# A state-space mixer with routed experts: the mixer's opening worked off between the expert groups

## The diff under test

- Everything runs in one block. Each engine reads `halve` after its share of expert groups 0 to 3 (`BEFORE_CHOICE = 4`, for VectorE after the adds of groups 0 and 1), and the branch for whole chunks takes the other groups along as functions (`turn`, `products`, `evacuate`, `store`, `fetch`, `add`, `gather`).
- In that branch groups 4 to 9 run alone. From group 10 on the first steps of the mixer stand between the groups on TensorE, ScalarE and VectorE; some stand behind the last group.
- The mixer no longer waits at its head for the stored rows. `early_in` waits for its first inputs, and `experts_done` stands on each engine ahead of the first use of a buffer that lies where the expert stage's buffers lie; buffers are declared in another order for it.
- The transposed rows of the experts use one PSUM pair (`e_T = pst[1]`) in place of two.
- In `pick` the intermediate is stored with the expert outermost. The last two of the four stores of the transposed tokens are issued behind the mixer's weights and behind the transposes of group 1.
- The branch for half chunks gets the same groups without interleaving.

```diff
-            e_T = [pst[0], pst[1]]
+            DT_LOADED = 64 + 16 * (XN_BUFS + 2 * 5)
+            e_T = pst[1]
+            BEFORE_CHOICE, GROUPS_IN = 4, SLOT_TILES // GROUP
...
# pick
-                        step(nc.vector.tensor_tensor(f1[:, part], logits[:, part], over(t64[0][:, part, None], *shape), ALU.is_equal))
-                        step(nc.vector.tensor_tensor(f1[:, part], f1[:, part], over(k("first")[:, None, :], *shape), ALU.mult))
-                        step(nc.vector.tensor_reduce(t64[2][:, part], f1[:, part], AX_X, ALU.max))
-                        step(nc.vector.tensor_tensor(hot_of[n].rearrange("p e t -> p t e"), f1[:, part], over(t64[2][:, part, None], *shape), ALU.is_equal))
+                    step(nc.vector.tensor_tensor(found[n], logits[:, part].rearrange("p t e -> p e t"), over(t64[0][:, None, part], *shape), ALU.is_equal))
+                    step(nc.vector.tensor_tensor(found[n], found[n], over(k("first")[:, :, None], *shape), ALU.mult))
+                    step(nc.vector.tensor_reduce(t64[2][:, part], found[n].rearrange("p e t -> p t e"), AX_X, ALU.max))
+                    step(nc.vector.tensor_tensor(hot_of[n], found[n], over(t64[2][:, None, part], *shape), ALU.is_equal))
...
# sync_prepare
+                put_turned(0)
+                put_turned(1)
+                sp.dma_start(lam_flat, rows[0:1, 2 * HEADS:].broadcast_to([P, 2 * HEADS * NBLK])).then_inc(lam_in, 16)
+                for dst, src in ((col[:, :], cols), (wl2[:, :], w_lora2), (wl2s[:, :], w_lora2s), (wout[:, :, :], w_out),
+                                 (win[:, :, :], w_in), (wl1[:, :, :], w_lora1)):
+                    sp.dma_start(dst, src).then_inc(weights_in, 16)
+
+                sp.wait_ge(e_turned[1], 1)
+                put_turned(2)
+                put_turned(3)
...
# tensor_prepare
+                def turn(g):
+                    i, b = divmod(g, 2)
+                    after(pe, e_evac[1 - b], i + b)
+                    for t in range(GROUP):
+                        pe.wait_ge(e_loaded[b][t], 16 * (i + 1))
                         for kt in range(KT):
+                            last = nc.tensor.transpose(e_T[:, kt, t * P:(t + 1) * P], e_in[b][:, t, kt * P:(kt + 1) * P], ident)
+                    last.then_inc(e_turned[b], 1)
...
+            def chosen(eng):
+                eng.wait_ge(dv, ROUTE_READ)
+                return eng.value_load(halve[0:1, 0:1], min_val=0, max_val=1)
+
+            def early_in(eng):
+                eng.wait_ge(dt_stored, DT_LOADED)
+
+            def experts_done(eng):
+                for b in range(2):
+                    eng.wait_ge(e_stored[b], 16 * E_HALF)
+
+            def rows_added(eng):
+                for b in range(2):
+                    eng.wait_ge(e_added[b], GROUP * E_HALF)
...
# tensor_mixer
-                nc.tensor.matmul(bank_y, ident, cst[:, 0:PAIRS * P], start=True, stop=True).then_inc(s["opened"], 1)
-                pe.wait_ge(m_zero, 2)
-                nc.tensor.matmul(bank_u[:, 0:PAIRS * HEADDIM], ident, state_in[0][:, :, :].rearrange("p q d -> p (q d)"), start=True, stop=True)
+                def group(g):
+                    turn(g)
+                    products(g - 1)
+
+                for n in range(BEFORE_CHOICE, 10):
+                    group(n)
+                early_in(pe)
+                group(10)
                 front_x(0, 0)
                 front_x(0, 1)
+                group(11)
                 front_x(0, 2)
+                group(12)
                 front_x(0, 3)
+                group(13)
                 front_x(0, 4)
                 front_theta(0)
+                group(14)
                 front_z_a(0)
+                group(15)
                 front_theta(1)
+                group(16)
                 front_z_b(0)
+                group(17)
+                products(GROUPS_IN - 1)
                 front_x(2, 0)
+                front_x(2, 1)
                 front_turn(0, 0)
-                front_x(2, 1)
                 front_x(2, 2)
+                rows_added(pe)
+                nc.tensor.matmul(bank_y, ident, cst[:, 0:PAIRS * P], start=True, stop=True).then_inc(s["opened"], 1)
                 front_x(2, 3)
                 front_x(2, 4)
                 front_turn(0, 1)
                 back_turn(0, 0)
+                pe.wait_ge(m_zero, 2)
+                nc.tensor.matmul(bank_u[:, 0:PAIRS * HEADDIM], ident, state_in[0][:, :, :].rearrange("p q d -> p (q d)"), start=True, stop=True)
...
# scalar_mixer
                 act.wait_ge(m_ready, 1)
-                for b in range(2):
-                    act.wait_ge(e_stored[b], 16 * E_HALF)
+                evacuate(10)
                 front_x(0, 0)
+                store(8)
                 front_x(0, 1)
+                group(11)
                 front_x(0, 2)
+                group(12)
                 front_x(0, 3)
+                group(13)
                 front_x(0, 4)
+                group(14)
+                front_lambda(0)
                 front_z(0, 0)
-                front_lambda(0)
+                group(15)
                 front_silu(0)
                 front_round(0)
                 front_exp(0)
+                group(16)
                 front_trig(0)
+                group(17)
...
# vector_mixer
-                for b in range(2):
-                    dve.wait_ge(e_stored[b], 16 * E_HALF)
-                nc.vector.memset(state_in[0][:, :, :], 0.0).then_inc(m_zero, 1)
-                nc.vector.memset(bank_s[:, :, :], 0.0).then_inc(m_zero, 1)
-                dve.wait_ge(m_zero, 2)
-                front_conv(0, 0, 6)
-                front_conv(0, 6, 10)
+                for n in range(BEFORE_CHOICE - 2, 10):
+                    fetch(n)
+                    add(n)
+                early_in(dve)
+                front_conv(0, 0, 2)
+                fetch(10, 0, 2)
+                front_conv(0, 2, 4)
+                fetch(10, 2, 4)
+                front_conv(0, 4, 6)
+                add(10)
+                fetch(11)
+                front_conv(0, 6, 7)
+                add(11)
...
                 front_cin(0)
+                fetch(17, 2, 4)
                 front_cin_sum(0)
+                add(17)
+                nc.vector.memset(bank_s[:, :, :], 0.0).then_inc(m_zero, 1)
                 front_bup(0)
                 front_cown(0)
                 front_cown_sum(0)
                 front_lamdt(1)
+                front_decay(1)
                 front_conv(2, 0, 6)
-                front_decay(1)
+                experts_done(dve)
...
# gpsimd_mixer
+                for n in range(BEFORE_CHOICE, 9):
+                    gather(n)
+                early_in(pool)
                 nc.gpsimd.memset(zero_dec[:, :], 0.0).then_inc(m_ready, 1)
+                for n in range(9, GROUPS_IN):
+                    gather(n)
+                experts_done(pool)
                 back_gather(0, 0)
```

More of the change, by code:

```diff
@@ new lines, in sync_prepare, with put, quad, put_turned @@
+            def sync_prepare(sp):
+                def put(g, b):
+                    sp.wait_ge(a_norm, g + 1)
+                    sp.wait_ge(a_half, g + 1)
+                    sp.dma_start(xn_d[bass.ds(g * GT, GT), :].rearrange("(t p) d -> p t d", p=P), a_xn[b]).then_inc(a_put[b], 16)
+                def quad(i):
+                    for b in range(AHEAD):
+                        g = AHEAD * i + b
+                        if not (isinstance(i, int) and i == 0):
+                            put(g - AHEAD, b)
+                        sp.dma_start(a_in[b], x[bass.ds(g * GT, GT), :].rearrange("(t p) d -> p t d", p=P)).then_inc(a_loaded[b], 16)
+                        if isinstance(i, int) and g == 0:
+                            for dst, src in ((cst[:, 0:FIRST_CONSTS], const[:, 0:FIRST_CONSTS]), (wsm[:, :, :], w_small),
+                                             (rowc[:, 0:HEADS], rows[0:1, 0:HEADS].broadcast_to([P, HEADS])),
+                                             (rowc[:, HEADS:], rows[0:1, HEADS:2 * HEADS].broadcast_to([P, HEADS]))):
+                                sp.dma_start(dst, src).then_inc(consts_in, 16)
+                        if g == AHEAD - 1:
+                            sp.dma_start(cst[:, FIRST_CONSTS:], const[:, FIRST_CONSTS:]).then_inc(rest_in, 16)
+                quads(sp, quad)
+                for b in range(AHEAD):
+                    put(GROUPS - AHEAD + b, b)
+                    if b == 1:
+                        sp.dma_start(ids, ids_d).then_inc(ids_in, 16)
+                sp.dma_start(w8, w_exp).then_inc(r_ew, 16)
+                sp.dma_start(b8, b_exp.rearrange("e d -> (e d)")[None, :].broadcast_to([P, EXPERTS * D_MODEL]).rearrange("p (e d) -> p e d", e=EXPERTS)).then_inc(r_ew, 16)
+                def put_turned(n):
+                    part = slice(n * (TOKENS // 4), (n + 1) * (TOKENS // 4))
+                    sp.wait_ge(a_evac, (n + 1) * (GROUPS // 4))
```

(202 more changed lines are left out.)

714 lines of the change are left out of this document (287 added, 427 removed).

## What the kernel has to compute

```python
x = L0_attn_x                                   # (8, 1024, 256) f32, 8192 tokens
xn = layernorm(x)
out = x + mixer(xn) + experts(xn)

def experts(xn):                                # 8 experts of 256 x 256
    logits = xt @ router_w + router_b
    gate, idx = max(softmax(logits)), argmax(softmax(logits))
    out_all = einsum('th,ehd->ted', xt, expert_w) + expert_b
    return gate * out_all[t, idx[t]]

def mixer(x):                                   # 512 inner channels, 8 heads of 64, 32 complex states
    zxbcdt = x @ in_proj_w.T                    # z, xBC, dt
    dt = softplus(dt + dt_bias)
    xBC = silu(causal_conv4(xBC))               # x_ssm, B, C
    theta = clip(theta_base + tanh(x @ theta_w1) @ theta_w2, -pi/2, pi/2)
    log_z = complex(-(lambda_base + eta * theta**2) * dt, theta * dt)
    y = scan over time, in chunks of 64, of exp(cumsum(log_z)), B, C, x_ssm * dt
    y = y + x_ssm * D
    g = y * silu(z)
    g = g * rsqrt(mean(g * g) + 1e-5) * norm_w
    return g @ out_proj_w.T
```

## Baseline

| | before |
| --- | --- |
| time, median of 3 runs | 1066.67 us (1065.23 to 1069.63) |
| profiled execution | 1063.3 us, its span 1061.5 us |
| TensorE busy | 945.8 us, 89% |
| VectorE busy | 908.5 us, 86% |
| ScalarE busy | 846.8 us, 80% |
| GpSimd busy | 405.7 us, 38% |
| mean granted TensorE clock | 0.962 of full speed |

### Profiler output for the unedited kernel

One profiled execution on the slowest core, in us unless ns is written; L12 is line 12 of the kernel. 1 busy time (PEld: TensorE's weight loads), 2 busy tenths in 40 slices (PEclk: granted clock), 3 DMA queues, 4 the chain that ended last, 5 costly groups with the idle time before them and its releaser, 6 DMA issues. The chain is left out here.

```text
span 1061.5 us, 26995 instructions
## 1 busy us (share of the span) xinstructions
PE 945.8 (89%) x9730; PEld 775.7 (73%) x9730; DVE 908.5 (86%) x1377; ACT 846.8 (80%) x1723; POOL 405.7 (38%) x347
## 2 busy tenths in 40 slices
PE   4983898876799999999999999999999999999895
PEld 2532666554688888788888888888888888888774
DVE  5878322259999999999999999999999999999961
ACT  4963221139889999999999999999999999999972
POOL 1313566300223324434343344434444444344432
PEclk9996899987999999999999999999999999999998
DMA  7999666615365766657575666766665757665652
GB/s 251 319 319 400 195 179 184 159 50 153 119 176 153 189 179 164 179 160 202 153 211 147 207 153 182 191 177 188 171 179 161 204 156 206 158 197 150 186 165 52
DMA packets 146080, 194.33 MB, mean 183 GB/s; under 512 B 16871, under 2 KB 106087, under 8 KB 144536
## 3 DMA queue, kind: packets, MB, share of 16 engines
q1 hardware_dynamic: 110744, 147.18, 42.2%
q0 software_dynamic: 24672, 34.36, 17.2%
q10 hardware_dynamic: 10528, 11.01, 3.0%
HBM read 76.49 MB, written 40.63 MB: 110 GB/s over the span
## 5 line engine op out<-in xcount | busy, mean ns | idle before, releaser
L933 PE MATMUL ps<-early,win 128*128 128x256 f32 x1152 | 276.1, 390 | 11.4 <-DVE theta L1422 7.0
L933 PEld LDWEIGHTS ps<-early,win 128*128 128x128 f32 x1152 | 216.8, 194 | 42.7 <-DVE theta L1422 7.4
L1626 POOL DMA_INDIRECT plus_tile<-expert_d,slot_of x64 | 139.9, 2187 | 190.4 <-DMA out<-plus_tile 121.3
L1415 DVE SCALAR_TENSOR_TENSOR conv<-x_pre,col,conv 128x512 f32<-128x512 f32 x240 | 162.9, 745 | 6.7 <-ACT conv L1166 6.7
L1648 POOL TENSOR_TENSOR rms<-ms,cst 128x1 f32<-128x1 f32 x64 | 65.5, 1023 | 189.5 <-ACT ms L1279 189.4
L1071 PE MATMUL ps<-wout,g 128*128 128x256 f32 x512 | 126.5, 391 | 6.1 <-ACT o_tile L1288 5.1
L1071 PEld LDWEIGHTS ps<-wout,g 128*128 128x128 f32 x512 | 94.8, 193 | 26.0 <-issue 14.0
L1632 POOL DMA_DIRECT2D plus_tile<-x x64 | 61.0, 958 | 99.0 <-ACT plus_tile L1272 98.9
L517 POOL DMA_INDIRECT r_tiles<-xn_d,token_of x72 | 69.4, 964 | 69.5 <-DVE token_of L433 30.8
L571 ACT ACTIVATE r_tiles<-ps 128x1024 f32<-128x1024 f32 x18 | 18.4, 1025 | 88.1 <-remote 60.0
L1051 PE MATMUL ps<-att,x_tok 128*64 128x128 f32 x1024 | 70.0, 278 | 19.9 <-DVE att L1512 19.2
(11 more groups left out here) (169 smaller groups left out, 2145.0 us busy)
## 6 DMA issues: line engine op xcount, KB each, us to landing
cin_s<-cin SPq DMA_DIRECT2D x64, 258.0 KB, 3.4
rep<-bc_d SPq DMA_DIRECT2D x128, 128.0 KB, 3.3
grow_s<-grow SPq DMA_DIRECT2D x64, 256.0 KB
bup_s<-bup SPq DMA_DIRECT2D x64, 256.0 KB, 3.3
cown_s<-cown SPq DMA_DIRECT2D x64, 256.0 KB, 2.4
expert_d<-r_tiles ACTq DMA_DIRECT2D x18, 512.0 KB
xn_d<-r_tokens SPq DMA_DIRECT2D x16, 512.0 KB, 4.4
xnT_d<-r_turned SPq DMA_DIRECT2D x4, 2048.0 KB
```

Of the source, the lines that this page charges most:

```text
L933: last = nc.tensor.matmul(dst, win[:, kt, n * P:(n + 1) * P], xn_in[b][:, kt, :], start=(kt == 0), stop=(kt == KT - 1))
L1415: nc.vector.scalar_tensor_tensor(conv[:, ct, :], x_pre[:, ct, tap:tap + PT], c("conv_w", ct * D_CONV + tap), conv[:, ct, :], ALU.mult, ALU ...
L1626: pool.indirect_dma_start(plus_tile[m % 2][ch][:, :], None, expert_d, bass.IndirectOffsetOnAxis(ap=slot_of[:, t:t + 1], axis=0)).then_inc( ...
```

## Expected

VectorE hardly stops from about 230 us, so work run ahead of that is time gained. TensorE's 10 us lead plus some 5 us of its idling, about 15, and about 1 for picks gave 1051 us, range 1039 to 1061.

## Timing with the edit

New time over old: 0.972, so faster.

| | before | after |
| --- | --- | --- |
| time, median of 10 runs | 1067.03 us (1062.10 to 1069.69) | 1037.22 us (1030.28 to 1041.85) |
| ratio, 95% interval | | 0.972 (0.9693 to 0.9746) |
| profiled execution's span | 1061.5 us | 1028.1 us |
| TensorE busy | 945.8 us | 930.2 us |
| VectorE busy | 908.5 us | 907.0 us |

The execution that was profiled took 1030.0 us, a little less than any of the ten timed runs, so the two spans differ by 33.4 us and the two medians by 29.8; places in the traces are to be set against the spans. VectorE does the same work as before (908.5 and 907.0 us busy), so what has gone is time in which it waited.

A forecast was written before the change was run, and what follows sets the result against it.

The forecast's parts named there:

- where the room was: Second half of expert groups: VectorE busy 10.7 of 39 us, hardly stopping from about 230 us; work moved ahead is time gained.
- the length of the eight groups: Last eight expert groups: 39 us of their own plus 16 us of projections, ending near 232 us if gathers kept up.
- slower gathers: GpSimd's gathers in the eight groups: 1.5 us each, 0.3 between, 2.1 us buffer wait every second group; end near 238 us.
- the lead that was carried to the end: Mixer's opening: TensorE 10 us ahead, VectorE 22; with some 5 of TensorE's 11 us idle, about 15 us gained.
- the picks: Steps finding each token's expert: a slow strided write of 1.98 us becomes a plain one, for about 1 us.
- The way to the other side: Slowed gathers and stuck VectorE adds stretch eight groups to 80 us, giving about 1073 us; slower by over 0.5%: chance 0.04.

## Looking back

### Why the gain was nearly twice the forecast

**The main cause.** The groups of expert tiles, when they run alone, are held to GpSimd's rhythm: eight gathers at 1.25 us and one wait of 2.1 us for two groups, 5.9 us a group, while TensorE needs at most 4.7 us for one (transposes 1.04, products 3.62) and VectorE 1.4. (What ends that wait the profile does not name; in the program it is the transposes that free the gathers' buffer.) With half of every product left out, thirteen groups still took 75.9 us, against 76.1. The change fills that room: 15 us of projections on TensorE and 22 us of VectorE's opening, all that stands ahead of its first product with B, run between groups 10 and 17, and the last expert products end at 219.5 us in place of 215.1. VectorE's first product with B starts 32.5 us earlier. Behind it VectorE is idle for 2.9 us up to 270 us and then for none up to 900 us, so the lead reaches the end: 33.4 us by the spans of the two traces, 29.8 by the medians. With all groups put first and everything else as in the change, the time was 1057.2 us: the interleaving is worth 20 us, the joined block 7.7.

**Right: where the room was.** The prediction read VectorE as nearly idle in the groups and saturated behind them, and held that what runs ahead of that point is time gained. With only the convolutions moved in (11 of 35 us of VectorE's work as the prediction counted it; the rows before give 10 of 31) the kernel took 1051.2 us, 6.0 us under the kernel with the groups first. In all the kernels that were run, VectorE's lead at its first product with B came out as time within 3 us.

**Wrong, and the term that carries the miss: the length of the eight groups.** The prediction let groups 10 to 17 begin at 177 us, called their length 39 us, and added 16 us of projections to it, which gave 232 us for their end, and 238 with slower gathers. They ended at 219.5 us. With that end in its sum and all else left as it was, TensorE's lead is 28.5 us in place of 10, and the sum gives 1032 us, 5 us from the measured time. These are the evacuations of group 10, before and in the changed kernel, and the windows from there to the end of the last expert products:

```profile
167.62 1.03 ACT L571 ACTIVATE r_tiles<-ps 128x1024 f32<-128x1024 f32 x1 [8.86 <-remote]
```

```profile
169.20 1.02 ACT L592 ACTIVATE r_tiles<-ps 128x1024 f32<-128x1024 f32 x1 [7.95 <-remote]
```

```profile
167.60:215.10 47.50, 39.55 (x184) 29.86 (x184) 12.77 (x36) 8.20 (x8) 22.74 (x24) 0.96 0.59 164
```

```profile
169.20:219.50 50.30, 49.21 (x251) 42.21 (x250) 35.27 (x67) 29.03 (x41) 24.18 (x24) 1.00 0.71 186
```

Before, the groups lasted 47.5 us with TensorE busy for 39.6 of them, so 8.0 us of it was TensorE waiting. That waiting was in the very window that the prediction quoted (33.1 busy of 39 us), and its sum did not use it. In the changed kernel they take 50.3 us with TensorE busy for 49.2: the projections, 15.2 us by their rows, lengthen them by 2.8 us. Of the rest, 6.9 us fill what was idle, and some 5.5 us are gone from TensorE's busy time: the groups' own work takes less in a stream without waits, at a granted clock of 1.00 where it had been 0.96, and rows that overlap are counted once.

**Wrong: slower gathers.** The prediction took 1.5 us for a gather beside a busy VectorE and 0.3 us between two, added the wait of 2.1 us for a buffer, and moved the end from 232 to 238 us. (Its own figures, 7.2 us and half of 2.1 us for each of eight groups, would have put it at 243.) Here are two gathers of the changed kernel beside the convolution steps, and two later ones in the mixer:

```profile
188.67 1.36 POOL L534 DMA_INDIRECT r_tiles<-xn_d,token_of  x1 [0.31 <-issue]
...
194.68 1.22 POOL L534 DMA_INDIRECT r_tiles<-xn_d,token_of  x1 [0.30 <-issue]
...
247.43 2.22 POOL L1729 DMA_INDIRECT plus_tile<-expert_d,slot_of  x1 [17.90 <-ACT plus_tile L1328]
253.67 6.04 POOL L1729 DMA_INDIRECT plus_tile<-expert_d,slot_of  x1 [4.02 <-ACT plus_tile L1328]
```

Between the groups, where VectorE still pauses (27.8 of 39 us busy), the longest took 1.36 us and most 0.95. And even near the supposed cost the term was too large: with an idle memset of 0.54 us ahead of each gather, 1.66 us in all, the groups ended 6.3 us later than in the changed kernel and the median was 1040.4 us, since a gather that is late finds its buffer free and the 2.1 us of waiting vanish. The two costs can't be added.

**Too small: the lead that was carried to the end.** The prediction had VectorE 22 us ahead and TensorE 10, and took TensorE's 10 and some 5 of the 11 us that TensorE idled between 247 and 290 us. With VectorE's 22 us the forecast would have been 1045 us, 8 us off in place of 14. Measured, VectorE's moved work was through at 228.7 us, not with the groups but 9.2 us behind them, in place of 259.4: 30.7 us earlier. TensorE's last projection for the first pair started 36.5 us earlier. The gain lies nearer to VectorE's number. That VectorE's lead alone decides was not isolated. Before the change TensorE's last projection had itself waited 7.0 us for VectorE's step on theta, so the two leads hang together, and the prediction's "past its last projection at 248" was partly VectorE's doing.

**Right in size, but without effect: the picks.** In the picks, the steps that find each token's expert, a strided write became a plain one, and the prediction gave that 1 us. The write fell from 1.98 to 0.56 us, but the comparison and the reduction that now read across the layout rose from 0.56 to 0.85 and from 0.55 to 0.81 us, which leaves 0.9 us. It does not show in the time: with the old picks and the old order of the stores in the changed kernel the ratio to before was 0.9731 (0.9687 to 0.9775), against 0.972. What the order of the stores won in the first groups (7.1 us at group 0) had shrunk to 1.5 us by group 4, behind a wait of 7.0 us on GpSimd, where it reads the flag that chooses the mixer's branch.

**The way to the other side.** The prediction's way to a slower kernel supposed that the groups would stretch to 80 us. They took 50.3.

The joined block's 7.7 us is the measured difference of two medians; how it divides between the wait for the stored rows, the start of a second block and the earlier groups was not tried.

### What to carry to other kernels

Before adding work to a stage, ask what paces it. If it is not the engine that gets the work, the work first fills that engine's idle time there, and only the rest lengthens the stage (here 2.8 us for 15.2 us of work). Measure the stage from its own first to its own last event and not from a window that was convenient. Don't add a producer's slowdown to its wait for a buffer; here the one ate the other. And when two engines get a lead, look first at the one that has no gap behind that point: here the time went with VectorE's lead, to within 3 us in every kernel run.

### What the runs showed of the hardware

TensorE's busy time fell by 15.6 us (945.8 to 930.2) for the same 9730 matmul records, and the mean granted clock rose from 0.962 to 0.977. Its last projection for the first pair, before the change:

```profile
236.19 1.03 PE L959 MATMUL ps<-early,wl2s 128*128 128x256 f32 x4
244.18 3.78 PE L933 MATMUL ps<-early,win 128*128 128x256 f32 x8 [6.97 <-DVE theta L1422]
```

and in the changed kernel, where expert products run ahead of it:

```profile
204.22 3.62 PE L709 MATMUL ps<-r_expw,r_tiles 128*128 x16
207.67 1.89 PE L972 MATMUL ps<-early,win 128*128 128x256 f32 x8
```

The same eight records take 3.78 us behind 7 us of waiting, at a granted clock of 0.50 (1.2 GHz), and 1.89 us in an unbroken stream at 1.00 (2.4 GHz). Here, work that moved from a stage with waits to one without took half the time.

A gather issued by GpSimd takes 0.94 to 0.95 us in the groups that run alone, where VectorE is mostly idle (20.0 of 76 us busy), and at most 1.36 beside convolution steps with pauses between them. The mixer's 64 gathers, where VectorE runs nearly without a pause, take 1.00 to 3.33 us, and one takes 6.04. This is VectorE's timeline of the changed kernel over that gather, which spans 253.67 to 259.71 us:

```profile
250.88 3.39 DVE L1487 SCALAR_TENSOR_TENSOR conv<-x_pre,col,conv 128x512 f32<-128x512 f32 x5
254.19 2.28 DVE L1564 TENSOR_TENSOR prods<-rep,cin 128x2048 f32<-128x2048 f32 x1
256.39 0.68 DVE L1530 SCALAR_TENSOR_TENSOR frac<-frac,angle 128x512 f32<-128x512 f32 x1
256.99 0.68 DVE L1570 TENSOR_TENSOR cown<-prods 128x512 f32<-128x512 f32 x1
257.60 0.68 DVE L1571 TENSOR_TENSOR cown<-prods 128x512 f32<-128x512 f32 x1
258.20 0.68 DVE L1509 TENSOR_TENSOR lam<-lam,early 128x512 f32<-128x512 f32 x1
258.80 1.22 DVE L1584 TENSOR_TENSOR att<-ps,cst 128x1024 f32<-128x1024 f32 x1
```

Each of these starts as the one before it ends, and nearly all read two tensors. The Trainium skill (GPSIMD Engine Reference, section Key points) says that GpSimd shares its SBUF interfaces with VectorE, with contention from instructions that have two SBUF inputs. The trace agrees in kind: such steps alone, with gaps, lengthened a gather by 0.4 us at most, and this run of them without gaps goes with 5 us more. That it is the lack of gaps which makes the difference is not shown: the mixer's gathers read another tensor beside other transfers, and one of them took 1.00 us (at 349.4 us) in a stretch in which VectorE did not pause either.
